# A two-layer graph network on eight cores: the filler matmuls ahead of the first product, that product's last two columns taken apart, and other engine orders

### Which function is being tuned?

```python
def gat(h, W, a, adj):
    Wh = h @ W
    s_i, s_j = Wh @ a[:F, 0], Wh @ a[F:, 0]
    e = leaky(s_i[:, :, None] + s_j[:, None, :])
    e = where(adj > 0, e, -9e15)
    return leaky(einsum('bij,bjf->bif', softmax(e, axis=1), Wh))

def attention(x, adj, Wq, Wk, Wv, Wg, bg):
    q, k, v = heads(x @ Wq.T), heads(x @ Wk.T), heads(x @ Wv.T)
    scores = where(adj != 0, q @ k.T / sqrt(32), -inf)
    c = softmax(scores) @ v
    gate = sigmoid(concat([c, x]) @ Wg.T + bg)
    return gate * x + (1.0 - gate) * c

h = maximum(layernorm(x), 0)
x = x + gat(h, W, a, adj)
h = maximum(layernorm(x), 0)
x = x + attention(h, adj, Wq, Wk, Wv, Wg, bg)
```

### What does the change do?

TensorE's list begins with `keep_warm(9, 0)`, then the first graph's transposes, and only then the one-row matmul of `vector_rows`. The first graph's products are taken with 256 columns once W is loaded, and `first_columns` adds the two score columns when `wa_made` is signalled. The other graphs' products keep 258 columns. There are 18 filler matmuls (9, 2, 3, 2, 2) where there were 19 (4, 2, 4, 9). The lists of all four compute engines are in another order, with other banks, and some steps change their engine: the residuals move from GpSimd to VectorE, several masks and weight splits from VectorE to GpSimd and some the other way. Branches on `POST` are added; `POST` is empty, so none is taken. The loads and stores are unchanged.

```diff
             def products(t, g, k):
+
                 if t == 0:
                     if g == 0:
+                        pe.wait_ge(w0_in, 16)
+                    if g == 1:
                         pe.wait_ge(wa_made, 1)
                     pe.wait_ge(h_out[g], 1)
                 ps = take(k, ("wh", t, g), wh_out, T * g + t + 1)
+                n = F + 2 if g else F
                 for f in range(FT):
-                    last = pe.matmul(ps[:, 0:F + 2], HT[g % 2][:, f, t * P:(t + 1) * P], w0s[:, f, :], start=(f == 0), stop=(f == FT - 1))
-                last.then_inc(wh_mm, 1)
+                    last = pe.matmul(ps[:, 0:n], HT[g % 2][:, f, t * P:(t + 1) * P], w0s[:, f, 0:n], start=(f == 0), stop=(f == FT - 1))
+                if g:
+                    last.then_inc(wh_mm, 1)
+
+            def first_columns():
+
+                pe.wait_ge(wa_made, 1)
+                for t in range(T):
+                    for f in range(FT):
+                        last = pe.matmul(ring["wh", t, 0][:, F:F + 2], HT[0][:, f, t * P:(t + 1) * P], w0s[:, f, F:F + 2], start=(f == 0), stop=(f == FT - 1))
+                    last.then_inc(wh_mm, 1)
...
             pe.wait_ge(c_made, 7)
-            keep_warm(4, 0); vector_rows(0); keep_warm(2, 1); feature_transposes(0, 1); keep_warm(4, 2)
-            products(0, 0, 2); products(1, 0, 3); feature_transposes(1, 4); sibling_rows(0, 5); products(0, 1, 6)
-            feature_transposes(2, 7); products(1, 1, 1); products(0, 2, 0); products(1, 2, 2); sibling_rows(1, 3)
-            graph_sum(0, 4); feature_transposes(3, 5); keep_warm(9, 6); sibling_rows(2, 6); bias_rows(7)
...
+            keep_warm(9, 0); feature_transposes(0, 0); vector_rows(1); products(0, 0, 2); products(1, 0, 3)
+            first_columns(); feature_transposes(1, 4); keep_warm(2, 5); sibling_rows(0, 5); keep_warm(3, 6)
+            feature_transposes(2, 6); products(0, 1, 7); products(1, 1, 0); keep_warm(2, 1)
+            feature_transposes(3, 1); graph_sum(0, 2); sibling_rows(1, 3); products(0, 2, 5); products(1, 2, 4)
+            bias_rows(6); products(0, 3, 7); sibling_rows(2, 0); products(1, 3, 2); feature_transposes2(0, 3)
+            keep_warm(2, 5); graph_sum(1, 5); qk_product(1, 0, 1); qk_product(0, 0, 4); values(0, 0)
...
@@ GpSimd
-            key_mask(0); gat_mask(0); key_mask(2); residual(0); gat_weights_norm(1); key_mask(3); residual(1)
-            query_mask(2); query_mask(3); gat_weights_norm(2); residual(2); residual(3); tile_sum(3, 0)
...
+            gat_mask(0); key_mask(0); gat_mask(1); weights(0); key_mask(2); weights(1); query_mask(0); query_mask(1)
+            query_mask(2); weights(2); gat_weights_norm(2); tile_sum(0, 0); tile_sum(1, 0); tile_sum(2, 0)
```

More of the change, by code:

```diff
@@ L30, in gnn_kernel @@
     SCALE = float(DK) ** -0.5
+    POST = ()
     rows = lambda v: v.rearrange("n (t p) c -> n p t c", p=P)
@@ L251, in scores_t @@
                 if o == 0:
-                    pe.wait_ge(m1_made[g], 1)
+                    if g not in POST:
+                        pe.wait_ge(m1_made[g], 1)
                     if g == 0:
@@ L256, in scores_t @@
                 ps = [take(ks[r], ("st", HG * o + r, g), p_exp, NH * g + HG * o + r + 1) for r in range(HG)]
-                for r in range(HG):
-                    pe.matmul(ps[r][:, :], identb[:, :], flat(M1[g][:, :, :]), start=True, stop=False)
+                if g not in POST:
+                    for r in range(HG):
+                        pe.matmul(ps[r][:, :], identb[:, :], flat(M1[g][:, :, :]), start=True, stop=False)
                 for r in range(HG):
@@ L261, in scores_t @@
                     pe.matmul(ps[r][:, :], sel[d, o, :], NMT[g % 2][d, :].rearrange("p (a n) -> p a n", a=1).broadcast_to([DK, T, N]),
-                              start=False, stop=False)
+                              start=g in POST, stop=False)
                 for t in range(T):
@@ L273, in weighted @@
                     pe.wait_ge(v_out, g + 1)
-                pe.wait_ge(p_exp, NH * g + HG * (o + 1))
+                if g in POST:
+                    pe.wait_ge(p_mask[g], HG * (o + 1))
+                else:
+                    pe.wait_ge(p_exp, NH * g + HG * (o + 1))
                 ps = take(k, ("pv", o, g), c_out, FT * g + o + 1)
@@ new lines, in _ @@
+            feature_transposes(2, 6); products(0, 1, 7); products(1, 1, 0); keep_warm(2, 1)
+            feature_transposes(3, 1); graph_sum(0, 2); sibling_rows(1, 3); products(0, 2, 5); products(1, 2, 4)
+            bias_rows(6); products(0, 3, 7); sibling_rows(2, 0); products(1, 3, 2); feature_transposes2(0, 3)
+            keep_warm(2, 5); graph_sum(1, 5); qk_product(1, 0, 1); qk_product(0, 0, 4); values(0, 0)
+            scores(0, 0, 3, 6, 5, 7); sibling_rows(3, 1); feature_transposes2(1, 2); graph_sum(2, 4)
@@ new lines, in _ @@
+            scores(1, 0, 0, 3, 1, 6); qk_product(1, 1, 2); qk_product(0, 1, 4); values(1, 5)
+            scores(0, 1, 7, 0, 2, 3); max_transposes(0, 1); scores_t(0, 0, 4, 6, 5, 1); graph_sum(3, 7)
+            scores_t(1, 0, 0, 2, 4, 3); scores(1, 1, 6, 5, 1, 7); weighted(0, 0, 0, added=4)
+            feature_transposes2(2, 2); gate_x(0, 4); qk_product(0, 2, 3); qk_product(1, 2, 2)
+            weighted(1, 0, 0, added=4); scores(0, 2, 6, 5, 3, 1); max_transposes(1, 2); feature_transposes2(3, 7)
@@ new lines, in _ @@
+            gate_c(0); scores_t(0, 1, 0, 2, 6, 5); scores(1, 2, 3, 4, 1, 7); qk_product(0, 3, 0)
+            qk_product(1, 3, 2); scores_t(1, 1, 6, 3, 5, 4); weighted(0, 1, 1, added=4); c_transposes(0, 7)
+            max_transposes(2, 0); values(2, 6); scores_t(0, 2, 3, 5, 0, 4); scores(0, 3, 2, 7, 6, 1)
+            weighted(1, 1, 3, added=4); values(3, 5); scores(1, 3, 0, 2, 4, 7); weighted(0, 2, 6, added=4)
+            c_transposes(1, 5); gate_x(1, 3); scores_t(1, 2, 1, 0, 2, 6); max_transposes(3, 4); gate_c(1)
@@ L356, in _ @@
+            scores_t(0, 3, 7, 1, 5, 0); weighted(1, 2, 4, added=4); gate_x(2, 2); scores_t(1, 3, 6, 3, 7, 4)
+            weighted(0, 3, 1, added=4); gate_c(2); c_transposes(2, 5); weighted(1, 3, 0, added=4); gate_x(3, 6, 3)
+            c_transposes(3, 7); gate_c(3, 0); gate_c(3, 1)
         @block.vector
@@ L399, in key_mask @@
                 dve.wait_ge(adjt_in[g], 16)
-                dve.tensor_scalar(M1[g][:, :, :], ADJT[g][:, :, :], 0.0, NEG, ALU.is_equal, ALU.mult).then_inc(m1_made[g], 1)
+                if g in POST:
+                    dve.tensor_scalar(M1[g][:, :, :], ADJT[g][:, :, :], 0.0, None, ALU.not_equal).then_inc(m1_made[g], 1)
+                else:
+                    dve.tensor_scalar(M1[g][:, :, :], ADJT[g][:, :, :], 0.0, NEG, ALU.is_equal, ALU.mult).then_inc(m1_made[g], 1)
             def gat_weights_norm(g):
@@ L492, in max_parts, with key_cut @@
                 dve.tensor_tensor(part[:, :, :, FT:2 * FT], NM[g % 2][:, :, :, :], part[:, :, :, 0:FT], ALU.subtract).then_inc(m_lo, 1)
+            def key_cut(u, g):
+                dve.wait_ge(m1_made[g], 1)
+                dve.wait_ge(p_exp, NH * g + u + 1)
+                dve.scalar_tensor_tensor(out=PT[u][:, :, :], in0=PT[u][:, :, :], scalar=BIG, in1=M1[g][:, :, :], op0=ALU.min,
+                                         op1=ALU.mult).then_inc(p_mask[g], 1)
             def tile_sum(u, g):
-                dve.wait_ge(p_exp, NH * g + u + 1)
+                if g in POST:
+                    dve.wait_ge(p_mask[g], u + 1)
+                else:
+                    dve.wait_ge(p_exp, NH * g + u + 1)
                 dve.tensor_tensor(PA[u][:, :], PT[u][:, 0, :], PT[u][:, 1, :], ALU.add).then_inc(p_add[FT * g + u // HG], 1)
@@ L552, in _ @@
-            mix_product(3, 1); output(3, 1)
+            selections(); statistics(0, 0); normalise(0, 0); statistics(0, 1); gat_vectors(); normalise(0, 1)
+            statistics(0, 2); key_mask(1); normalise(0, 2); features_out(1); gat_maxima(0); statistics(0, 3)
+            normalise(0, 3); gat_inverse(0); gat_weights_norm(0); gat_mask(2); key_mask(3); residual(0)
+            statistics(1, 0); gat_maxima(1); normalise(1, 0); gat_mask(3); gat_inverse(1); gat_weights_norm(1)
+            gat_maxima(2); relu_low(0); gate_bias(); weights(3); residual(1); gat_inverse(2); statistics(1, 1)
@@ new lines, in _ @@
+            query_mask(3); normalise(1, 1); score_max(0, 0); score_max(1, 0); relu_low(1); score_max(2, 0)
+            score_max(3, 0); score_max(4, 0); score_max(5, 0); score_max(6, 0); score_max(7, 0); max_parts(0)
+            gat_maxima(3); score_max(0, 1); score_max(1, 1); gat_inverse(3); gat_weights_norm(3); score_max(2, 1)
+            score_max(3, 1); residual(2); statistics(1, 2); residual(3); statistics(1, 3); normalise(1, 2)
+            tile_sum(5, 0); normalise(1, 3); tile_sum(4, 0); tile_sum(7, 0); relu_low(2); attention_out(0, 0)
@@ new lines, in _ @@
+            score_max(4, 1); score_max(5, 1); score_max(6, 1); score_max(7, 1); max_parts(1); attention_out(1, 0)
```

(31 more changed lines are left out.)

49 lines of the change are left out of this document (8 added, 41 removed).

### What does the profiler show before the change?

The page is one execution under the profiler, slowest core; times in us unless marked ns, Lnnn a source line. Parts: engine busy times, 40 slices in busy tenths (PEclk is TensorE's granted clock), DMA queues, the critical chain, the costliest instruction groups (busy, mean ns, idle before and its releaser), DMA issues.

```text
span 112.1 us, 2494 instructions; the slowest of 8 cores (110.9 to 112.2 us)
## 1 busy us (share of the span) xinstructions
PE 103.3 (92%) x892; PEld 73.2 (65%) x892; DVE 75.1 (67%) x281; ACT 63.7 (57%) x147; POOL 39.0 (35%) x46
## 2 busy tenths in 40 slices
PE   2999999989999999999999999999999999999900
PEld 1257688468996897568657856976966575656800
DVE  2659379697999997767968331969926471446561
ACT  4112699977795273489433559452228865679070
POOL 7009542597961400428000366600007001152600
PEclk9999999999999999999999999999999999999997
DMA  3699989200000000000000000200000020000023
GB/s 78 194 286 292 230 210 314 84 0 3 6 0 0 6 0 0 0 0 0 9 0 0 0 6 0 94 6 0 0 0 6 0 94 0 6 3 0 0 94 97
DMA packets 6158, 5.93 MB, mean 53 GB/s; under 512 B 513, under 2 KB 6145, under 8 KB 6146
## 3 DMA queue, kind: packets, MB, share of 16 engines
q1 hardware_dynamic: 6146, 5.77, 17.7%
HBM read 4.72 MB, written 1.05 MB: 51 GB/s over the span
## 4 chain that ended last, share of the span: by engine, by line
PE 85%; ACT 9%; issue 2%; DVE 1%; POOL 1%; POOLq 0%; DVEq 0%
PE bank L238 8%; PE bank L144 7%; PE bank L278 7%; PE bank L145 7%; PE bank L146 7%; PE bank L258 6%; PE bank L322 6%; PE bank L266 6%; PE bank L178 5%; PE bank L194 5%; PE bank L154 4%; PE bank L261 3%; PE bank L288 3%; PE bank L332 2%; ACT E L602 2%; PE bank L169 2%
## 5 line engine op out<-in xcount | busy, mean ns | idle before, releaser
L737 POOL TENSOR_TENSOR PA<-PT 128x256 f32<-128x256 f32 x17 | 13.0, 780 | 37.4 <-ACT PT L642 37.3
L478 DVE CUSTOM_DVE_ANT_0 SM<-bank,MN 128x256 f32<-128x256 f32 x64 | 22.7, 418 | 1.8 <-PE bank L238 1.8
L642 ACT ACTIVATE PT<-bank 128x512 f32<-128x512 f32 x32 | 17.0, 598 | 11.6 <-PE bank L266 11.6
L733 POOL TENSOR_TENSOR X<-X,HR 128x512 f32<-128x512 f32 x4 | 5.9, 1484 | 14.0 <-ACT HR L616 14.0
L496 DVE TENSOR_TENSOR PA<-PT 128x256 f32<-128x256 f32 x15 | 6.7, 460 | 4.8 <-ACT PT L642 4.5
L178 PE MATMUL bank<-w0s,HT 128*128 128x258 f32 x32 | 9.2, 437 | 0.1
L238 PE MATMUL bank<-KT,QT 32*128 32x256 f32 x128 | 9.2, 400 | 0.0
L724 POOL TENSOR_SCALAR M<-ADJT 128x512 bf16<-128x512 int32 x3 | 6.0, 2003 | 8.6 <-DMA ADJT<-in_adjt 8.5
L154 PE MATMUL bank<-identb 128*128 128x512 bf16 x19 | 6.9, 510 | 2.1 <-POOL identb L693 2.1
L278 PE MATMUL bank<-PT,V 128*32 128x256 f32 x128 | 8.6, 385 | 0.0
L258 PE MATMUL bank<-M,identb 128*128 128x512 bf16 x32 | 8.2, 380 | 0.2 <-ACT PT L642 0.2
(11 more groups left out here) (119 smaller groups left out, 247.3 us busy)
## 6 DMA issues: line engine op xcount, KB each, us to landing
X<-in_x SPq DMA_DIRECT2D x4, 256.0 KB, 5.9
ADJT<-in_adjt SPq DMA_DIRECT2D x4, 256.0 KB, 8.0
ADJ<-in_adj SPq DMA_DIRECT2D x4, 256.0 KB, 8.4
out_dram<-OUT SPq DMA_DIRECT2D x3, 256.0 KB, 2.6
w0s<-in_w SPq DMA_DIRECT2D x1, 256.0 KB, 5.1
raw<-in_wq SPq DMA_DIRECT2D x1, 256.0 KB, 8.4
raw<-in_wk SPq DMA_DIRECT2D x1, 256.0 KB, 9.1
raw<-in_wv SPq DMA_DIRECT2D x1, 256.0 KB, 10.7
```

Of the source, the lines that this page charges most:

```text
L478: last = dve.tensor_tensor_reduce(out=SM[u][:, t, :], in0=ring["s", u, g][:, t * N:(t + 1) * N], in1=MN[g][:, t, :], scale=-1.0, scalar=BI ...
L642: act.activation(flat(PT[u][:, :, :]), ring["st", u, g][:, :], ACT.Exp, scale=SCALE).then_inc(p_exp, 1)
L737: pool.tensor_tensor(PA[u][:, :], PT[u][:, 0, :], PT[u][:, 1, :], ALU.add).then_inc(p_add[FT * g + u // HG], 1)
```

### How long did it take before?

| | before |
|---|---|
| median of 3 runs | 114.13 us (113.96 to 114.8) |
| the profiled execution's own time | 114.13 us |
| its span, slowest core | 112.2 us (cores 110.9 to 112.2) |
| TensorE matmuls busy | 103.3 us, 92% |
| VectorE busy | 75.1 us, 67% |
| ScalarE busy | 63.7 us, 57% |
| GpSimd busy | 39.0 us, 35% |
| chain of waits, share of the span | TensorE 85%, ScalarE 9% |

### What was expected?

TensorE was taken to bound the kernel; savings of 1.0, 0.4, 1.2 and 0.7 us, less 0.9 for the two columns, left 2.4 us, less 0.3 for waits. Forecast 112.0 us, range 110.5 to 113.8 us.

### Faster or slower?

Change in run time: +0.7%.

| | before | after |
|---|---|---|
| median | 114.04 us (113.73 to 114.8, 4 runs) | 116.19 us (114.5 to 117.56, 4 runs) |
| ratio of after to before | | 1.007, interval 1.004 to 1.010 |
| the profiled execution's own time | 114.13 us | 114.5 us |
| its span, slowest core | 112.2 us (110.9 to 112.2) | 112.6 us (111.2 to 112.6) |
| TensorE matmuls busy | 103.3 us, 92% | 101.3 us, 90% |

The change made the kernel 0.7% slower, not 2% faster. The ratio takes undisturbed runs alone (114.5 and 115.07 us after); in the two others, which the medians hold, two cores each stood about 4 us above the rest. Experiments 5, 7 and 8 come to those cores.

The account below looks back on a forecast made before the run.

Parts of the forecast that it names:

- nine full matmuls in a row: TensorE's start: nine fillers at about 0.43 us, from 2.14 to 6.0 us, end the 1.2 GHz clock sooner.
- the sum: Start of TensorE's queue: savings of 1.0, 0.4, 1.2 and 0.7 us, less 0.9 us, leave 2.4 us.
- The one-row matmul: TensorE's start: spends 2.00 us at the slow clock and saves 1.0 us.
- The first product: TensorE's first products: 3.03 us less eight records at 0.225 us saves 1.2 us.
- the transposes: First transposes on TensorE: 0.85 us at the slow clock, saving 0.4 us.
- The fillers: TensorE's filler matmuls: ten slow and nine fast become nine slow and nine fast, saving 0.7 us.
- The two columns: First graph's score columns, taken apart: eight short records at 0.11 us add 0.9 us.
- whatever its queue saves near the start should be saved at the end, unless the new orders open waits: TensorE is busy for all of a 10 us stretch far from the start, so the start's 2.4 us should carry through.
- those waits: New order of masks, weight splits and residuals on GpSimd and VectorE: 0.3 us taken off for new waits.
- The end: Later products, scores and weighted sums stay and everything else is order; no time was put on the end.
- The strongest way to no gain: Clock rises at about 12 us as before, first products stay slow, masks are delayed: 114.3 us; within 1% had 0.21.
- The second half of it: GpSimd's longer list delays masks that later stages need; part of the case of 114.3 us.

Follow-up runs that it names:

- Experiments 5: The changed kernel with the copy features_out(1) on ScalarE, VectorE's key_mask(1) and four GpSimd mask steps done later; 116.86 to 117.4 us, ratio 1.0271.
- 7: The changed kernel with five filler matmuls at the start instead of nine; 117.16 us in the median, ratio 1.0275.
- 8: The changed kernel with the one-row matmul behind the first products, two fillers in its place, gat_vectors behind the second normalisation; 116.67 to 116.98 us, ratio 1.0242.

### Why was the prediction wrong?

The main cause: the new start does save about 1.3 us, but in the new lists TensorE waits for VectorE near the start and loses 1.0 us of it, and the end behind TensorE becomes 0.4 us longer. With the new start alone, in the old lists, the five of eight cores whose clock stayed up ended TensorE's work at 105.11 us in the median, against 106.36 before. In the changed kernel it ended at 106.08 us, and from there to the end of the span took 5.86 us instead of 5.45: the median core's span went from 111.7 to 112.05 us, and the kernel took 1.007 (1.004 to 1.010) of the time before. The new lists on the old start took 1.0046 (1.0023 to 1.0069), with TensorE's end unchanged at 106.34 us and the same longer end behind it.

Point by point:

- That nine full matmuls in a row end the slow clock sooner was right. The median core's first products ended at 10.07 us instead of 12.27, and with five fillers in place of nine no core rose early and the kernel took 117.16 us.
- Some terms of the sum were mis-sized, because all were read on one core of the profile, which was among the last to rise. The one-row matmul saved 0.95 us, as forecast (1.0). The first product saved 0.6 us (medians of 2.62 and 1.99 us) and not 1.2; the transposes, forecast at 0.4, saved almost nothing (1.06 and 1.02 us), since the rise mostly came behind them. The fillers were put at 0.7 us for one slow filler less, but one slow filler took 0.47 us by the trace before; they gave about 0.3, as the first product started 1.3 us sooner, of which the row and the transposes are 1.0. The two columns cost 1.0 us, about as forecast (0.9). At their end the lead is 1.3 us, where 2.4 were forecast.
- The step that failed is "whatever its queue saves near the start should be saved at the end, unless the new orders open waits", with 0.3 us taken off for those waits. TensorE was full from 90 to 100 us, but between 8 and 50 us its idle time rose from 1.15 to 2.8 us in the median core. In the mean of the cores 1.4 us of it are waits for VectorE's normalised features and score columns, of which there were none before. Another 0.7 us is one wait at about 43.5 us for ScalarE's copy of the first graph's score maxima: the new list has the transposed scores straight behind the transposes of the maxima, where the old one had the fourth graph's sum between them. Only because TensorE's busy time fell as well, by 1.4 us after 12 us in the new lists on the old start, is its end no later than before.
- Near the start VectorE's queue decides. It took the first graph's reciprocal 1.2 us after ScalarE had its sums (before 0.03), and the first graph sum started at 17.93 us, as before (17.88). Ahead of the reciprocal stands the fourth graph's normalisation. It took 1.4 us in the median core instead of 0.62, which is 0.8 of the 1.2 us, and it began about 0.4 us later against ScalarE's sums. What stretches it is the weight split that moved from VectorE to GpSimd and now runs beside it: in ten profiles the 51 normalisations that began with such a split under way took 1.18 us or more, and the 101 with GpSimd idle took 0.62 or less. In the three cores of the new lists in which the fourth graph's normalisation took 0.62 us, because the split began behind it, the reciprocal followed ScalarE by 0.03 us.
- Two other explanations do not suffice by themselves. The one-row matmul now stands behind the transposes, so the reductions of `gat_vectors` start at 8.0 to 8.9 us instead of 6.2 to 6.8. But with the new start in the old lists they start as late, VectorE is as full, and the reciprocal is on time; and with the old start in the new lists they start at 6.2 to 6.8 us and the reciprocal is 1.0 us late.
- With the copy of the second graph's features back on ScalarE and five mask steps done later, the six cores with an early clock ended TensorE's work at 105.31 us and had spans of 110.95 us in the median against 112.05. So it is shown that where these VectorE and GpSimd steps stand costs 0.8 us at TensorE's end. The first graph sum did not come earlier (18.03 us), as the normalisation and then the scaling of the first graph's features by the reciprocals still fell beside GpSimd's weight splits; the gain arose at the second graph sum, 25.37 instead of 26.10 us. That moving the splits back would give the rest is argued and was not run.
- The Trainium skill ("SBUF — State Buffer", section "SBUF: two separate sides") says that VectorE in its two-port mode and GpSimd exclude each other from a shared pair of ports for whole instructions. The traces agree for the splits, with 1.18 us and more. They do not for GpSimd's masks: of 88 normalisations that by the recorded times lay within one mask of 1.9 to 2.2 us, none took over 0.97 us and 36 took under 0.63, and the measurement decides.
- The end was taken as unchanged, a term put at nothing. In all eight cores VectorE's last output ends 3.50 to 3.52 us behind TensorE's last matmul, where it was 2.99 to 3.00. The third graph's gate product, now on VectorE, pushes the last graph's differences behind it. With these few steps put back it is 2.99 to 3.00 us again, though the kernel then took 1.0126, since ScalarE waited for gate matmuls that the new TensorE list has later. About 0.3 of the 0.5 us come with a gap of 0.22 us in VectorE's last steps whose cause is open: with VectorE relieved near the start, the same order at the end took 3.2 us.
- The strongest way to no gain was named as the clock rising where it rose before, at 114.3 us. That the time came near it is luck: in all eight cores of the profile the clock rose between 5.6 and 7.6 us, where before it was 9.5 to 12.0. The second half of it, GpSimd's longer list, was right in place and wrong in kind: it is not late masks that hold TensorE but slower VectorE.

The median of 116.19 us holds more than the ratio. Four of 32 cores in the changed kernel's executions had spans over 115 us; before, none of 152 reached 112.6, and with the old start in the new lists none of 80 passed 113.6. So such cores come with the start and not with the lists. In traces of kernels with the same start, 3 of 48 cores kept the low clock until about 18 us, and their spans were 114.8 to 115.2 us. With five fillers every core stayed low through most of the first products. With the one-row matmul moved behind the products the clock rose early in all eight traced cores but fell later in all of them. That the changed kernel's own slow cores are late risers is argued from their spans, as they were not traced. One of the two executions behind the ratio, of 115.07 us, also holds one core at 113.1 us, with the others at 112.1 or less; cores whose clock fell, with the new start in the old lists, had 112.3 to 114.1. So a part of the 0.7% may be such a fall.

### What carries over to other kernels?

Read a saving at the start on every core, and follow it step by step (products, exponentials, reciprocal, sum) to the point from which the difference to the other kernel stays the same; the waits ahead of that point are what spent it, and the queue that is full at the end of the program may be fed by another engine there. Work moved to an idle GpSimd is not free for a VectorE that is busy beside it: compare the duration of the same instruction with and without it, and by the kind of GpSimd work. A busy share near 100% does not show that an engine holds the others: here VectorE was as full in lists that kept the saving. Nine full matmuls in a row raised the clock early in 45 of 48 cores here and five in none of 8, and thin matmuls and waits behind the rise brought it down again in some; such a start has to be judged by the slowest core of many executions, not by one profile.

### What did the hardware show unexpectedly?

- The granted clock in the windows stood at 1.00 from the start, though matmuls ran at half rate: nine of 512 columns took 4.02 us (0.43 us each), and 0.215 us each later. Only falls after the first rise showed there, as 0.50. The first rise is read from durations or from the trace's own clock records.
- With the same start, 45 of 48 cores rose between 4.9 and 7.6 us, and three at 18.0 to 18.2. The Trainium skill ("TensorE: Matmul & The Clock Gate", section "What's actually happening") says that the window in which activity is judged runs freely and doesn't start with the kernel, so that the point of the rise varies; the traces agree, with that spread.
- A one-row matmul of 512 columns, matmuls of two columns and waits of 1.5 to 1.7 us, one behind the other, brought the clock from 1.00 to 0.50 for over 3 us, in 3 of 8 cores with the shorter stretch of them and in 8 of 8 with the longer. With full matmuls put between the steps behind them it fell in none of the 8 cores traced.
- The same two float32 instructions of VectorE (128 x 256 each, SBUF to SBUF) took 0.59 to 0.62 us with GpSimd idle, 0.60 to 1.5 us beside GpSimd's masks alone, and 1.18 to 1.77 us where a GpSimd subtraction of two operands was under way when they began.
